# Two attention layers with a mixture of experts between them: passes alternated through the step, and a running mean by a scan

## The diff under test

In the first layer A and B units alternate through the whole step: A0 B5 A1 B6 A2 B7 A3 B0 A4 B1 A5 B2 A6 B3 A7 B4. B5 to B7 belong to sequence k-2 (lag 2), B0 to B4 to sequence k-1 (lag 1). The last values (units 6 and 7), the division and the output projection move from positions 1, 1 and 11 to 9, 10 and 14. In the second layer the centred values are projected in transposed form beside the skip term, VectorE sums them along the tokens with a scan, multiplies by 1/(t+1) and adds the result; the copy of the centred values on ScalarE and the two products with the table go.

```diff
@@ -947,15 +952,21 @@
...
 
-    def __init__(self, count):
+    def __init__(self, count, even):
         self.count = count
-        self.order = [("A", 0), ("A", 1), ("A", 2)]
+        if even:
+            self.order = []
+            for j in range(count):
+                d = (j - 3) % count
+                self.order += [("A", j, 0), ("B", d, 2 if j < 3 else 1)]
+            return
+        self.order = [("A", 0, 0), ("A", 1, 0), ("A", 2, 0)]
         for j in range(count - 3):
-            self.order += [("B", j), ("A", j + 3)]
-        self.order += [("B", j) for j in range(count - 3, count)]
-
-    def exists(self, k, kind):
-        return 0 <= (k if kind == "A" else k - 1) < B
+            self.order += [("B", j, 1), ("A", j + 3, 0)]
+        self.order += [("B", j, 1) for j in range(count - 3, count)]
+
+    def exists(self, k, lag):
+        return 0 <= k - lag < B
 
...
@@ -1012,11 +1023,11 @@
...
     else:
-        e_full, e_evac = sem("e_full"), sem("e_evac")
+        e_full, e_evac, shaped = sem("e_full"), sem("e_evac"), sem("shaped")
         fin_done = sem("fin")
...
     STACK_DMAS = 2
-    PROJECT = 10 if layer else 11
+    PROJECT = 10 if layer else 14
     GROUPS = 4
...
@@ -1026,7 +1037,7 @@
...
 
-    COUNT = {"QK": 2, "V": 3 if layer else 2, "E": 1, "Y": 1, "M": 1}
+    COUNT = {"QK": 2, "V": 2, "E": 2, "Y": 1, "M": 1}
 
...
@@ -1157,12 +1168,12 @@
...
 
-            def add_bias(s, j, slot):
+            def add_bias(s, j, lag, slot):
                 heads, c, _ = heads_of("B", j)
                 off = P * (1 - c)
-                dve.wait_ge(full["B"], NU * s.n(-1) + j + 1)
-                if s.has(-2):
-                    dve.wait_ge(pv_done, NU * s.n(-2) + j + 1)
+                dve.wait_ge(full["B"], NU * s.n(-lag) + j + 1)
+                if s.has(-lag - 1):
+                    dve.wait_ge(pv_done, NU * s.n(-lag - 1) + j + 1)
                 nc.vector.tensor_tensor(probs[:, j, :].rearrange("p (h n) -> p h n", n=T),
...
@@ -1187,7 +1198,13 @@
...
                 dve.wait_ge(on_done, s.n(-2) + 1)
+                n = 2 * s.n(-2)
+                nc.vector.tensor_tensor_scan(cum[:], v.onesT[:], misc[:, T:2 * T], 0.0, ALU.mult, ALU.add).then_inc(e_evac, 1)
                 nc.vector.tensor_tensor(on[:], misc[:, 0:T], on[:], ALU.add).then_inc(e_evac, 1)
+                dve.wait_ge(e_evac, n + 2)
+                nc.vector.tensor_tensor(cum[:], cum[:], v.share, ALU.mult).then_inc(shaped, 1)
+                dve.wait_ge(shaped, n + 1)
+                nc.vector.tensor_tensor(on[:], on[:], cum[:], ALU.add).then_inc(shaped, 1)
 
...
@@ -1226,11 +1243,14 @@
...
                     rest_two(dve, nc.vector, s)
-                for pos, (kind, j) in enumerate(U.order):
-                    if layer == 0 and pos == 1 and s.has(-2):
+                for pos, (kind, j, lag) in enumerate(U.order):
+                    if layer == 0 and pos == 10 and s.has(-2):
                         divide(s)
-                    if U.exists(s.k, kind):
-                        (maximum if kind == "A" else add_bias if layer == 0 else lambda *a: None)(s, j, U.slot(s.k, pos))
+                    if U.exists(s.k, lag):
+                        if kind == "A":
+                            maximum(s, j, U.slot(s.k, pos))
+                        elif layer == 0:
+                            add_bias(s, j, lag, U.slot(s.k, pos))
                     if kind == "A" and j == NU - 1 and s.has():
...
@@ -1276,17 +1296,12 @@
...
                     act.wait_ge(pv_done, NU * (s.n(-3) + 1))
-                w = P if layer == 0 else 2 * P
-                pv = misc[:, 0:2 * w].rearrange("p (c a n) -> p c a n", c=2, n=P)
+                pv = misc[:, 0:2 * P].rearrange("p (c n) -> p c n", c=2)
                 dst = vpad[:, b].rearrange("p c (i w) -> p c i w", w=40)
...
                     nc.scalar.activation(dst[:, 4 * c:4 * c + 4, :, 0:HD],
-                                               pv[:, c, 0, :].rearrange("p (q i d) -> p q i d", q=4, i=4), ACT.Copy
+                                               pv[:, c, :].rearrange("p (q i d) -> p q i d", q=4, i=4), ACT.Copy
                                          ).then_inc(v_evac, 1)
-                if layer:
-                    if s.has(-3):
-                        act.wait_ge(e_full, s.n(-3) + 1)
-                    nc.scalar.activation(vcen[:, b], pv[:, :, 1, :], ACT.Copy).then_inc(v_evac, 1)
 
...
@@ -1294,9 +1309,9 @@
...
 
-            def exponential(s, j, slot):
+            def exponential(s, j, lag, slot):
                 if layer == 0:
-                    act.wait_ge(used["B"], NU * s.n(-1) + j + 1)
+                    act.wait_ge(used["B"], NU * s.n(-lag) + j + 1)
                     nc.scalar.activation(probs[:, j, :], probs[:, j, :], ACT.Exp).then_inc(exp_done, 1)
...
@@ -1343,7 +1358,7 @@
...
                     kind, j, back = former
-                    pe.wait_ge(used[kind], NU * s.n(back - (kind == "B")) + j + 1)
+                    pe.wait_ge(used[kind], NU * s.n(back) + j + 1)
 
...
@@ -1376,12 +1391,12 @@
...
 
-            def second_pass(s, pos, j):
-
-                b, o = s.buf(-1), ring[:, U.slot(s.k, pos)]
+            def second_pass(s, pos, j, lag):
+
+                b, o = s.buf(-lag), ring[:, U.slot(s.k, pos)]
                 heads, c, w = heads_of("B", j)
                 if j == 0:
-                    pe.wait_ge(max_ld[b], 16 * (s.turn(-1) + 1))
+                    pe.wait_ge(max_ld[b], 16 * (s.turn(-lag) + 1))
                 slot_free(s, pos)
...
@@ -1446,42 +1461,43 @@
...
                     projections(s)
-                for pos, (kind, j) in enumerate(U.order):
-                    if layer == 0 and pos == 1:
+                for pos, (kind, j, lag) in enumerate(U.order):
+                    if layer == 0 and pos == 9:
                         last_values()
...
                         pe.wait_ge(xb_done, s.n() + 1)
-                        n = P if layer == 0 else 2 * P
-                        w = v.wv0[:] if layer == 0 else v.wv1[:].rearrange("p a n -> p (a n)")
+                        w = v.wv0[:] if layer == 0 else v.wv1[:, 0, :]
                         for c in range(2):
-                            mm = nc.tensor.matmul(misc[:, n * c:n * c + n], xb[:, P * c:P * c + P], w,
+                            mm = nc.tensor.matmul(misc[:, P * c:P * c + P], xb[:, P * c:P * c + P], w,
                                                   start=True, stop=True)
...
                         misc_free(pe, s, "E")
-                        nc.tensor.matmul(misc[:, 0:T], v.wvs[:], batch_tokens(s, -2), start=True, stop=False,
-                                         skip_group_check=True)
-                        vc = vcen[:, s.buf(-2)]
-                        nc.tensor.matmul(misc[:, 0:T], vc[:, 0], cst[:, C_UT:C_UT + T], start=False, stop=False,
-                                         skip_group_check=True)
-                        nc.tensor.matmul(misc[:, P:T], vc[:, 1], cst[:, C_UT + T:C_UT + T + P], start=False, stop=True,
-                                         skip_group_check=True).then_inc(e_full, 1)
+                        nc.tensor.matmul(misc[:, 0:T], v.wvs[:], batch_tokens(s, -2), start=True, stop=True)
+                        nc.tensor.matmul(misc[:, T:2 * T], v.wv1[:, 1, :], batch_tokens(s, -2), start=True, stop=True
+                                         ).then_inc(e_full, 1)
                     if pos == PROJECT and s.has(-2):
                         misc_free(pe, s, "Y")
-                        pe.wait_ge(on_done, s.n(-2) + 1)
+                        if layer:
+                            pe.wait_ge(shaped, 2 * (s.n(-2) + 1))
+                        else:
+                            pe.wait_ge(on_done, s.n(-2) + 1)
                         for c in range(2):
...
                         mm.then_inc(y_full, 1)
-                    if U.exists(s.k, kind):
-                        (first_pass if kind == "A" else second_pass)(s, pos, j)
-                    if kind == "B" and j >= 3 and j % 2 and s.has(-1):
-                        values(s, -1, j - 3)
-                        values(s, -1, j - 2)
+                    if U.exists(s.k, lag):
+                        if kind == "A":
+                            first_pass(s, pos, j)
+                        else:
+                            second_pass(s, pos, j, lag)
+                    if kind == "B" and j >= 3 and j % 2 and U.exists(s.k, lag):
+                        values(s, -lag, j - 3)
+                        values(s, -lag, j - 2)
                     if layer and pos == 4 and s.has(-2):
```

More of the change, by code:

```diff
@@ L142, in build @@
         v.bo = sb("bo", [P, D])
+        v.onesT = sb("onesT", [P, T])
         v.cols = sb("cols", [P, 8])
@@ L162, in build @@
         v.on = sb("on", [P, T])
+        v.share = v.cst[:, C_UT:C_UT + T]
+        v.cum = sb("cum", [P, T])
         v.yt = sb("yt", [P, T])
@@ L174, in build @@
```

(26 more changed lines are left out.)

## The program it belongs to

```python
def L0_attn(x):
    q, k, v = heads(x @ w_qkv + b_qkv)
    attn = softmax(q k^T / sqrt(8) + rpe_bias)           # 16 x 16 x 256 x 256
    return (attn @ v) @ w_out + b_out
def L0_ffn(x):   # every token through its 2 best of 8 experts, weighted
    ...
def L1_attn(x):
    q, k = split(x @ qk_w + qk_b); v = x @ v_w
    attn = softmax(causal(q k^T / sqrt(8)))
    uniform = tril(ones) / row                            # row t: mean of tokens 0..t
    new = resid_gain * attn + skip_gain * eye - centre_gain * uniform
    return (new @ v) @ cproj_w
def L1_ffn(x):
    return x @ W.T + b + (x @ V_r) @ C.T
xn = layernorm(x); x = x + L0_attn(xn) * silu(L0_ffn(xn))
xn = layernorm(x); x = x + L1_attn(xn) * silu(L1_ffn(xn))
```

## Baseline

| what | value |
|---|---|
| time, median of 3 (lowest, highest) | 1070.65 us (1070.4, 1071.19) |
| profiled execution: its time, its span | 1071.1 us, 1069.3 us |
| busy share PE, DVE, ACT, POOL over the span | 82%, 67%, 43%, 36% |
| 250 to 400 us (first layer), of 150 us: PE, DVE, ACT, POOL busy | 136.42, 137.35, 71.32, 14.08 us |
| 820 to 1060 us (second layer), of 240 us: PE, DVE, ACT, POOL busy | 232.39, 143.79, 118.59, 92.83 us |

### Profiler output for the unedited kernel

How to read it: one execution, slowest core, us unless ns; L and a number is a source line. 1 busy time by engine, 2 the same in 40 slices (tenths; PEclk the granted TensorE clock), 3 DMA queues, 4 the chain that set the end, 5 groups by cost and what they waited for, 6 DMA issues and landing times. The chain is left out here.

```text
span 1069.3 us, 22706 instructions
## 1 busy us (share of the span) xinstructions
PE 874.4 (82%) x7827; PEld 556.2 (52%) x7846; DVE 719.6 (67%) x1180; ACT 462.2 (43%) x824; POOL 379.9 (36%) x369
## 2 busy tenths in 40 slices
PE   1884868899989998987999999326389999999996
PEld 0832434555545554543555555225266677777773
DVE  5564858988999999885665656265355666666662
ACT  1261424454444444434433434158255454545442
POOL 7017770000111000000676777472132434352523
PEclk9996988999999999996999999756799999999999
DMA  4887442222323332213122211240535353535320
GB/s 131 236 136 165 109 112 61 63 62 61 74 60 74 82 67 60 61 25 117 43 55 54 57 54 52 65 116 1 118 86 107 82 110 85 109 85 109 85 56 11
DMA packets 105383, 88.08 MB, mean 82 GB/s; under 512 B 12549, under 2 KB 97353, under 8 KB 102265
## 3 DMA queue, kind: packets, MB, share of 16 engines
q1 hardware_dynamic: 96636, 76.41, 31.2%
q0 software_dynamic: 4352, 8.99, 2.8%
q10 hardware_dynamic: 4352, 2.10, 0.8%
HBM read 45.56 MB, written 41.11 MB: 81 GB/s over the span
## 5 line engine op out<-in xcount | busy, mean ns | idle before, releaser
L1156 DVE TENSOR_REDUCE mx<-ps 128x4 f32<-128x1024 f32 (+1 forms) x224 | 269.8, 1218 | 126.0 <-PE ps L1370 88.1
L1300 ACT ACTIVATE probs<-probs 128x1024 f32<-128x1024 f32 x128 | 135.3, 1057 | 178.6 <-DVE probs L1166 176.1
L1166 DVE TENSOR_TENSOR probs<-ps,tabB 128x1024 f32<-128x1024 f32 x128 | 152.5, 1213 | 4.0 <-PE ps L1390 4.0
L1419 PE MATMUL ps<-probs,vpad 128*32 128x256 f32 (+1 forms) x2048 | 134.3, 363 | 14.5 <-ACT probs L1300 14.1
L1305 ACT ACTIVATE probs<-ps 128x1024 f32<-128x1024 f32 x96 | 96.5, 1023 | 99.9 <-PE ps L1428 43.5
L1123 POOL TENSOR_TENSOR probs<-probs 128x512 f32<-128x512 f32 x64 | 79.0, 1264 | 141.7 <-PE ps L1419 141.7
L1362 PE MATMUL ps<-tabA,eyeb 128*128 128x512 bf16 x256 | 99.2, 387 | 31.1 <-DVE probs L1166 18.0
L1110 POOL TENSOR_TENSOR qkr<-qkf,qk 128x512 f32<-128x512 f32 x28 | 32.3, 1154 | 252.2 <-ACT qk L1267 252.2
L1364 PE MATMUL ps<-ks,qs 96*128 96x256 bf16 x512 | 99.5, 275 | 0.0
L758 POOL TENSOR_TENSOR probs<-probs 128x256 f32<-128x256 f32 x72 | 53.3, 740 | 104.5 <-ACT probs L712 95.8
L1390 PE MATMUL ps<-qs,ks 99*128 99x256 bf16 x512 | 76.2, 278 | 16.9 <-DVE mx L1156 11.4
(11 more groups left out here) (222 smaller groups left out, 1594.1 us busy)
## 6 DMA issues: line engine op xcount, KB each, us to landing
parts_d<-qk SPq DMA_DIRECT2D x64, 192.0 KB, 2.3
qs<-parts_d SPq DMA_DIRECT2D x32, 384.0 KB, 4.9
ks<-parts_d SPq DMA_DIRECT2D x32, 384.0 KB, 6.7
parts_d<-qk SPq DMA_DIRECT2D x64, 128.0 KB, 1.9
slots_in<-probs SPq DMA_DIRECT2D x1, 4680.0 KB
probs<-slots_in SPq DMA_DIRECT2D x72, 65.0 KB, 1.8
parts_d<-qk SPq DMA_DIRECT2D x64, 64.0 KB, 1.6
probs<-mixed SPq DMA_DIRECT2D x16, 256.0 KB, 3.4
```

What stands on the lines that cost most here:

```text
L1156: nc.vector.tensor_reduce(mx[:, s.buf(), t, heads[0]:heads[-1] + 1], ring[:, slot].rearrange("p (h n) -> p h n", n=w), AX.X, ALU.max).then ...
L1166: nc.vector.tensor_tensor(probs[:, j, :].rearrange("p (h n) -> p h n", n=T), ring[:, slot].rearrange("p (h n) -> p h n", n=T), v.tabB[:, h ...
L1300: nc.scalar.activation(probs[:, j, :], probs[:, j, :], ACT.Exp).then_inc(exp_done, 1)
L1419: mm = nc.tensor.matmul(od[32 * q:32 * q + 32, T * what + t0:T * what + T], lhs, probs[:, j, w * n:w * n + w], start=(j == 0 and what == 0 ...
```

## Timing with the edit

| what | before | after |
|---|---|---|
| time, median of 10 (lowest, highest) | 1071.18 us (1070.1, 1076.69) | 1147.08 us (1140.52, 1149.92) |
| profiled execution: its time, its span | 1071.1, 1069.3 us | 1140.41, 1138.6 us |

What follows compares the result with a forecast made beforehand. It took VectorE's work and gaps to set the first layer's step and TensorE to limit the second layer. 1070.65 + 28 (first layer) - 5 (second layer) = 1094 us, range 1072 to 1112.

Steps and rivals of the forecast that it cites:

- a perfect alternation: First layer: strictly alternating A and B units would take away VectorE's two large gaps, 1.05 and 0.67 us, near 2 us a step.
- The rival outcome of about 1036 us: Ring of three covers the first-layer edge, VectorE nearly gapless at 21.7 us a step, plus second-layer gain; faster given 0.14.
- the step's edge would be exposed: First layer, where steps meet: TensorE waits for A7's maximum and projections start late; VectorE idle 4.7 us instead of 2.0.
- The walk through the step that gave 26.1 us: One first-layer step followed with the trace's durations: VectorE idle 4.7 us, a step of about 26.1 us, 2.5 longer.
- the first three steps' loss hides: First layer: the first three steps' loss disappears behind VectorE's 10.9 us wait for scattered rows in step 2.
- 4 us come back: First layer, step 2: the addition waiting for scattered rows stands later in the step, which gives back about 4 us.
- The second layer, -5 us: Second layer: work taken off TensorE, with key loads already just in time, counted as 0.3 us a step, -5 us.
- 28 us for the first layer: First layer's total: 13 steps at 2.5 us longer, less 4 us given back, +28 us.

## Review

### Why the direction was right and the size less than a third of the measured one

**The main cause.** A first-layer step went from 23.64 to 29.29 us, because the new order leaves TensorE without permitted work at the step's edge, and because its granted clock then falls to half for about 6 us, just where it has to catch up. At the edge it waits 2.21 us to turn the maxima that VectorE has just finished, and then 0.35 to 1.24 us before the query and key projections, which wait for ScalarE's copy behind an exponential. It stands another 2.21 us during VectorE's division; behind that wait the clock stayed up in most steps.

The runs split the 5.65 us. With matmuls that compute nothing in all three waits, and every dependency as it was, the clock stayed at 1.00 and a step took 26.77 us, so 2.52 us are the clock. With the turning and the projections moved off the step's edge as well, it took 24.48 us, so 2.29 us are the edge. The rest, 0.84 us, belongs to the alternated order with its later places for values, division and projections; no run takes these apart. Over 13 steps this is 33 + 30 + 11 = 74 us, against 73.0 measured from step 2, where an addition of VectorE waits for rows that DMAs scatter, to the experts.

The parts depend on each other. With the edge taken apart and no filler at all a step took 25.06 us and the kernel 1091.56 us, so the edge together with the clock that it brought down is 4.23 of the 5.65 us, or 55.5 of the 75.9.

**That a perfect alternation would give back VectorE's old gaps of 1.05 and 0.67 us, near 2 us a step: no.** Even with the edge taken apart and the clock held, VectorE had gaps of 0.69, 0.32, 1.23 and 0.24 us, 2.48 us in all against 1.88 in a step of before, and each before a unit ahead of which TensorE does something else: two units of values in a row (1.87 us), the value projection, the output projection. Interleaving A and B leaves these lumps as they are. The rival outcome of about 1036 us, a ring of three slots that covers the edge, did not come for two reasons: the edge was not covered, and even where it was taken out these gaps stayed.

**That the step's edge would be exposed, with gaps of 0.1, 1.8, 1.6, 0.6, 0.2 and 0.4 us: right, nearly to the row.** In a step of the changed kernel with matmuls that compute nothing in its two edge waits, at full clock, the gaps were 0.20, 1.57, 1.62, 0.54, 0.23 and 0.69 us, together 4.85 against 4.7. That step was still 26.9 and not 26.1 us, for VectorE worked 21.87 us in it, and 26.1 less 4.7 leaves 21.4, less than the 21.6 that the prediction itself reads in the trace of before.

**The clock: the step that failed.** The walk through the step that gave 26.1 us took every matmul at the duration that it has in the trace of before, where the clock was 1.00. It found TensorE standing still at the edge and did not ask what this does to the matmuls behind it, so the clock's term was nothing. In the trace after, 6.3 us behind the edge ran at 0.50, the query and key projections took 2.07 us instead of 1.13, and VectorE's gaps there grew to 2.54 and 3.14 us. This is 2.52 us x 13 = 33 us, by far the largest part of what the forecast lacked. The Trainium skill tells of a like case in "TensorE: Matmul & The Clock Gate", section "HAM oscillation — how this bites in real kernels": a matmul kernel whose groups are parted by DMA waits of about 3 to 5 us is throttled again in each of its K-tiles and pays each time. The trace agrees that the cost recurs, with a dip in each of the eight steps from 282 to 519 us; the waits here are shorter, 2.21 and 0.35 to 1.24 us, and not every wait brings a dip.

**That the first three steps' loss hides behind the 10.9 us in which VectorE waits for the scattered rows, and that 4 us come back because the waiting addition stands later in its step: half right.** The wait was 10.45 us after against 10.92 before, so steps 0 to 2 did hide. But nothing came back. The addition moved later, and three B units of each sequence moved into the step behind: counted from the waiting addition, either kernel has 13 full steps and 12 more units to go, and the stretch behind the last full step's addition takes 36.3 us before and 35.8 after. In all it is 344.0 us before and 417.0 after. The wait also ended 2.4 us later. That need not come from the change: with only the second layer changed it ended later still, at 165.8 us (161.7 before, 164.1 after). The forecast was 28 us for the first layer; it came to 73.0 + 2.4 = 75.4.

**The second layer, -5 us: about right in the traces, not shown by the times.** In the changed kernel the distance to before fell from 75.4 to 69.3 us over this layer, a step from 17.51 to 17.09 us. With the second layer's part alone a step took 17.24 us, but the time was 1071.35 us beside 1073.35, with an interval (0.9956 to 1.0009) that includes no change. From the experts' first clipping to the end it is 563.7 us in the trace of before and 557.5 to 561.5 in those of the seven kernels with the new second layer, one trace each. TensorE's weight loads waited 6.7 us for key loads in 200 us of trace, 2.2 before. It fits this that part of the work taken off TensorE turned into waiting, but no run isolates it.

The medians stand 75.9 us apart and the profiled executions 69.3. The longer executions of the changed kernel had the lower mean granted clock over the span (0.904 at 1149.92 us, 0.913 at 1140.52); in which stretch they lose the rest is in no trace here.

### What to carry to other kernels

When a change lets TensorE stand still, even for about 2 us as here, forecast the matmuls behind the pause at half clock as well as at full, and look at the granted clock of short stretches, not at the mean of the whole run. Before units are put in a finer alternation, look for the lumps between them (a pair of value products, a projection, a division) and for what waits for the last unit of a step: the old order had three B units behind the last maximum, and TensorE turned the maxima there without a wait. A filler of matmuls that compute nothing is a quick test of how much of a loss is clock and how much is dependency.

### What the runs showed of the hardware

- Useless work made the kernel faster: 27 matmuls of 128x256 bf16 a step that compute nothing, in TensorE's waits, took it from 1147 to 1123 us, 20 more to 1117 us.
- A pause of 2.2 us doesn't always bring the clock down. With the edge taken apart, the same 2.21 us wait during the division was followed by 4 us at 0.57 of the clock in one step and by 1.00 in another: four of twelve steps took about 26.2 us, the others 24.5 to 24.7 (the last 23.7). With the copy of the maxima moved ahead of the last exponential, the 2.22 us wait at the edge was followed by full clock and the 2.21 us wait during the division by a dip, in each step from 219 to 500 us. What decides between the two was not measured.
- The scan over 128x256 from PSUM took 0.676 us, the multiplication of the same size, from SBUF, 0.424. "DVE: opcode table, instruction layouts, handler registers and perf-mode slots" of the Trainium skill, section "6. Datapath and trigger behaviour", says that the built-in scan runs at half throughput; the trace agrees in direction, with a ratio of 1.6.
